# Attention on one core: TensorE's order within a unit, and the order of the heads, changed

### What does this kernel compute?

```python
x  = L0_attn_x                                  # (4, 1024, 256)
xn = layernorm(x)
q, k = rope(split(xn @ Wq + bq)), rope(split(xn @ Wk + bk))   # 16 heads of 16
v    = split(xn @ Wv + bv)
scores = einsum('bhnd,bhmd->bhnm', q, k) / sqrt(256)
attn   = merge(softmax(scores) @ v) @ Wo + bo
# experts (8): softmax router, top_k rows by expert, gelu(X @ W1 + b1) @ W2 + b2, scatter-add
out = x + attn + ffn(xn)
```

### What does the change do?

The four score tiles go through the heads in the order 0, 1, 2, 3 instead of 2, 0, 1, 3, on TensorE and ScalarE alike. The first maxima tile's two products come behind tile 0 and tile 1, instead of before and behind tile 2, so that tile 2 is the last ahead of the output products. In turn units the transposes come behind tile 1 instead of tile 0, and both products of the first maxima tile come between them and tile 2. What follows the output products stays.

```diff
 HEAD_OF = (2, 0, 3, 1)
-T_ORDER = (2, 0, 1, 3)
+T_ORDER = (0, 1, 2, 3)
...
                     next(ahead, None)
-                    if u == TURN_B and not first:
-                        turn_outputs(g, 1, False)
-                    if u == TURN_A:
-                        turn_outputs(g + 1, 0, last)
+                    if u == TURN_A or (u == TURN_B and not first):
+                        next(ahead, None)
+                        if u == TURN_B:
+                            turn_outputs(g, 1, False)
+                        else:
+                            turn_outputs(g + 1, 0, last)
+                        step(0)
+                    else:
+                        step(0)
+                        next(ahead, None)
+                    step(1)
                     next(ahead, None)
-                    step(0)
-                    next(ahead, None)
-                    step(1)
                     outputs(g, par, turns, u)
```

### What did one profiled run look like?

The page is one execution under the profiler, slowest core; times in us unless marked ns, Lnnn a source line. Parts: engine busy times, 40 slices in busy tenths (PEclk is TensorE's granted clock), DMA queues, the critical chain, the costliest instruction groups (busy, mean ns, idle before and its releaser), DMA issues. The chain is left out here.

```text
span 1332.1 us, 24404 instructions
## 1 busy us (share of the span) xinstructions
PE 1217.3 (91%) x7334; PEld 716.3 (54%) x7334; DVE 1020.6 (77%) x1290; ACT 759.2 (57%) x1392; POOL 523.8 (39%) x534
## 2 busy tenths in 40 slices
PE   5977599999999999999999999988899999999997
PEld 4754233333333333333333333326698899899887
DVE  7599777898888888888888888814657557656853
ACT  5655146778787878787878787772423322412320
POOL 2542102667667667664000000004443455355343
PEclk9999568999999999999999999999999999999999
DMA  8356601233122322231111011007623533453422
GB/s 254 69 211 229 185 13 40 70 81 88 56 81 76 87 62 75 76 94 41 44 45 56 25 44 45 1 1 235 218 27 108 130 62 82 118 100 55 108 32 32
DMA packets 113811, 115.12 MB, mean 86 GB/s; under 512 B 39889, under 2 KB 87772, under 8 KB 113760
## 3 DMA queue, kind: packets, MB, share of 16 engines
q1 hardware_dynamic: 90672, 92.86, 23.3%
q0 software_dynamic: 23088, 21.66, 8.8%
HBM read 67.00 MB, written 68.44 MB: 102 GB/s over the span
## 5 line engine op out<-in xcount | busy, mean ns | idle before, releaser
L1145 DVE TENSOR_REDUCE mx<-psum 128x1 f32<-128x1024 f32 x512 | 606.7, 1220 | 83.4 <-PE psum L982 82.2
L1127 ACT ACTIVATE pt<-psum 128x512 f32<-128x512 f32 x1024 | 535.9, 602 | 135.2 <-PE psum L969 130.1
L982 PE MATMUL psum<-kst,qst 48*128 48x512 f32 x1024 | 407.3, 480 | 23.3 <-DVE mx L1145 14.9
L969 PE MATMUL psum<-qst,kst 50*128 50x512 f32 x1024 | 385.6, 455 | 34.2 <-ACT pt L1127 18.3
L969 PEld LDWEIGHTS psum<-qst,kst 50*128 50x128 f32 x1024 | 171.2, 187 | 323.7 <-ACT pt L1127 291.9
L940 POOL DMA_INDIRECT slot_rows<-stage,where x256 | 250.8, 980 | 100.0 <-issue 68.9
L997 PE MATMUL psum<-pt,vgr 128*17 128x512 f32 x2048 | 274.6, 608 | 0.7 <-ACT pt L1127 0.7
L982 PEld LDWEIGHTS psum<-kst,qst 48*128 48x128 f32 x1024 | 172.9, 192 | 57.9 <-DVE mx L1145 39.3
L1511 PE MATMUL psum<-w_high,h_high 128*128 128x256 f32 x512 | 145.0, 283 | 0.0
L1511 PE MATMUL psum<-w_high,h_low 128*128 128x256 f32 x512 | 144.2, 282 | 0.0
L1511 PE MATMUL psum<-w_low,h_high 128*128 128x256 f32 x512 | 143.4, 280 | 0.0
(11 more groups left out here) (141 smaller groups left out, 1235.9 us busy)
## 6 DMA issues: line engine op xcount, KB each, us to landing
w<-in_W SPq DMA_DIRECT2D x16, 1024.0 KB, 6.7
qst<-q_parts SPq DMA_DIRECT2D x192, 64.0 KB
kst<-k_parts SPq DMA_DIRECT2D x192, 64.0 KB
rows<-slot_rows SPq DMA_DIRECT2D x8, 1060.0 KB, 5.7
q_parts<-parts SPq DMA_DIRECT2D x16, 512.0 KB, 2.9
k_parts<-parts SPq DMA_DIRECT2D x16, 512.0 KB, 2.8
vgr<-values SPq DMA_DIRECT2D x16, 272.0 KB, 3.0
stage<-xrow POOLq DMA_DIRECT2D x32, 132.5 KB, 2.5
```

The lines of the kernel that those rows point to most:

```text
L969: pe.matmul(ps[:, TB + BANK[("tile", u * HG + n)], :], kst[rows, par, j % HP, kt // 4, kt % 4 * P:(kt % 4 + 1) * P], qst[rows, par, half, ...
L982: last = pe.matmul(ps[:, SB + 2 * (slot_of(s) % 2) + half, :], qst[rows, par, qt // 4, j % HP, qt % 4 * P:(qt % 4 + 1) * P], kst[rows, par ...
L1127: act.activation(pt[:, u % 2, j, :], ps[:, TB + BANK[("tile", u * HG + n)], :], ACT.Exp, scale=SCALE).then_inc(exp_done, 1)
L1145: dve.tensor_reduce(mx[:, qt // 4, j, qt % 4:qt % 4 + 1], ps[:, SB + 2 * (slot_of(s) % 2):SB + 2 * (slot_of(s) % 2) + 2, :] .rearrange("p ...
```

### What were the times without the change?

| what | before |
|---|---|
| runs | 1330.17, 1337.25, 1331.25 us (median 1331.25) |
| profiled execution, its time | 1333.72 us |
| profiled execution, span | 1332.1 us |
| PE busy | 1217.3 us (91%) |
| DVE busy | 1020.6 us (77%) |
| ACT busy | 759.2 us (57%) |
| in 400 to 500 us (attention): PE, DVE, ACT busy | 94.11, 89.03, 78.05 us |

### Faster or slower?

Change in run time: +0.77%.

| | before | after |
|---|---|---|
| median of 18 runs each | 1331.65 us | 1342.47 us |
| range | 1327.43 to 1343.12 us | 1333.01 to 1354.53 us |
| profiled execution, its time | 1333.72 us | 1337.38 us |
| profiled execution, span | 1332.1 us | 1335.7 us |

The ratio after to before is 1.0077, with a 95% interval of 1.0053 to 1.0102: the change costs 0.5 to 1.0%. Ratios leave out an execution that is over 1.5% above the fastest of its kernel (here the one of 1354.53 us). The executions of one kernel scatter by 15 us and more, and their times follow the mean granted TensorE clock, given as a share of full speed (0.957 to 0.976 after the change, and, in the experiments' runs, 0.956 to 0.975 for the kernel before).

The account below looks back on a forecast made before the run. The prediction took the attention stage to be bound by a loop through TensorE and ScalarE, with VectorE close behind. Nothing from ordinary units plus 29 x 0.24 = 7.0 us in turn units gave 1338.0 us, between 1328 and 1345 us.

Parts of the forecast that it names:

- the serial pass: Turn units: tile 2 follows the first maxima tile's second product in the same upper rows; 0.24 us in 29 units, 7.0 us.
- the ordinary units gain nothing: Ordinary units: the loop does not contain the moved maxima product, so nothing was expected from moving it.
- the new row conflicts in the ordinary units: Tiles 0 and 2 share rows with products ahead; the 0.60 us between tiles 1 and 2 has room for 0.24 us.
- the strongest way to a faster kernel: Ordinary units: tile 2 without companion starts output products 0.05 us earlier; some 210 units, 10 us, time 1328 us.
- The side of the 0.5% mark: Whole kernel: faster by over 0.5% chance 0.12, within 0.5% 0.42, slower by over 0.5% 0.46.

### Why was the prediction right, and where it fell short?

The main cause lies in the 29 turn units, the units in which TensorE also transposes (unit 12 of groups 0 to 14, unit 4 of groups 1 to 14). There tile 2, the third of a unit's score tiles 0 to 3, of which tile 3 comes behind the output products, now lies in the same upper rows of TensorE as both products of the first maxima tile, which come ahead of it, and runs after them instead of beside them. The maxima tile waits for VectorE and begins no earlier than before (2.06 us after tile 3, before 2.05), so the pass adds to the unit. A turn unit takes 4.16 us instead of 3.91, a group of 16 units 44.93 instead of 44.47; 29 x 0.23 = 6.7 us. It was shown from both sides. With that change in the turn units alone the kernel took 1343.67 us against 1337.27 (ratio 1.0062, 1.0020 to 1.0104), and with the old heads' order put back in those units alone, all else changed, it took 1334.82 us (ratio 0.9976, 0.9939 to 1.0012). The later place of the transposes is not the cause: with the new issue order and the old heads' order in all units the transposes stand where they do after the change, and the turn unit takes 3.90 us, the kernel 1329.98 us (ratio 0.9966, 0.9933 to 0.9998).

- That the serial pass costs 0.24 us in each of 29 units, 7.0 us in all: right. It measured 0.23 to 0.25 us a unit, and nothing later gave it back; the unit behind the turn unit takes 404.98 to 407.58 us, 2.60, as any other.
- That the ordinary units gain nothing, because the loop from tile 3 by its exponential, tile 2 and the output products back to tile 3 does not contain the maxima product that was moved: right. They take 2.59 to 2.60 us before and after (2.76 us, before and after, for the first unit of each half of the queries), and the output products still follow tile 2 by 0.43 us. The Trainium skill, in "TensorEngine Tiling (Array Packing)", Key Properties, states that a change of tiling mode drains TensorE. The trace agrees so far: the output products use all 128 rows, and their weight load comes 0.24 us after the end of tile 2's, with a companion beside tile 2 or without.
- That the new row conflicts in the ordinary units fit into the wait for the exponential: right. The second product of the first maxima tile begins at 399.15 us and tile 2 at 399.40, 1.18 us after tile 3, where it was 1.19 us. The order of issue is what makes room: with the heads' order alone, and that product still issued behind tile 2, every unit grew by 0.23 us, and a group from 44.47 to 48.18.
- That the strongest way to a faster kernel was tile 2 reaching the output products 0.05 us earlier: it did not happen, since the distance is the same 0.43.
- The time, about 1338 us: too low by 4.5. The step that fell short is the sum itself, which held the clock of each execution to be the same as in the runs that it started from, and had no term for it. The measured difference of the medians is 10.8 us. At equal mean granted clock it is 1341.3 - 1333.7 = 7.6, with a standard error of 0.4, near the 6.7 of the turn units and the 7.0 forecast. The other 3 us are put down to lower clocks in the executions after the change (mean 0.969). That is inferred and not shown: the clocks of the runs of the kernel before in that comparison were not recorded, and by the slope of 9.4 us for 0.01 of clock they would have had to be 0.972 in the mean, an estimate. The same unchanged kernel, measured again beside the experiments, had a median of 1337.27 us at 0.966, 5.6 us above its 1331.65, so such a shift needs no change of the kernel. The kernel with the turn units alone changed ran at a mean of 0.967, beside 0.966 for the kernel before: nothing there says that the slower turn units lower the clock. Whether the whole change does was not tried beside the kernel before.
- The side of the 0.5% mark was in part luck. The 7.0 us forecast are 0.53% of the time, close to the border between two outcomes that were given nearly the same chance (0.46 for slower, 0.42 for within 0.5%). That the measured ratio, 1.0077, lies clear of that border owes, on the same inference, something to the clocks, which the working left out.
- The profiled executions, one of each kernel, differ by 3.6 us only. From the transpose of maxima at about 248 us to the last one at about 870 us (before) or 876 us (after), which takes in 27 of the 29 turn units, the kernel after is 6.4 us slower (628.15 and 621.79 us), 0.24 us for each of the 27; ahead of that stretch it is 1.2 us faster and behind it 1.6. In 220 to 240 us its granted clock was 0.74, where the kernel before had 0.57.

### What carries over to other kernels?

Where products use only half of TensorE's rows, a new order has to be read pair by pair in each variant of the loop body: the 14 ordinary units of a group were unharmed, and the two with the transposes lost the pair and made the loss that the traces show. A product moved out of a waiting place gains nothing if what stays there waits as long without it. And when executions of one kernel differ by more than the effect, compare distances in the trace at full clock, or times at equal clock, before explaining the rest of a ratio.

### What was not expected of the hardware?

In this kernel products in opposite row halves keep their pairing although one is issued behind two of the other half. With the old heads' order and the new issue order tile 2 was issued last in the turn unit, and began at 397.95 us, 0.08 us behind the first maxima product and 0.26 us ahead of the second. The Trainium skill, in "TensorE: Matmul & The Clock Gate", Part 3 (The mechanism), describes a reorder window that pulls a weight load with a non-conflicting row group ahead of products in flight; the trace fits that for the load, which is recorded at 397.95 us, while the first maxima product (397.87 to 398.37 us) was in flight. The same section says, though, that products keep strict order in start and end, and here the one issued later is recorded as starting earlier: the record decides.

The granted clock is worth more here than the change. At half of it (1.2 GHz) a group of the kernel with the heads' order alone took 75.27 us instead of 48.18, and it was granted half in all of 300 to 500 us, although TensorE shows 100% busy from 300 to 400 us. Why it was granted no more there is open.
